# Adding twelve pairs of product halves on VectorE in a bilinear interaction kernel

## The diff under test

The fours of blocks 4 to 10 in the last part are 23; of every second one (12 fours, visits 217 to 265) VectorE adds the halves in place, right behind its multiplication for the second visit, and TensorE then leaves out the sum matmuls of that second visit. A semaphore tells TensorE that the addition is done; VectorE itself waits for its own multiplication before it adds. Batches, lags and everything else stay.

```diff
 ADDED_OF = {v: k for k, v in enumerate(ADDED)}
+
+EARLIER = [v for v in FOURS if 4 <= STEPS[VISITS[v][1][0]][1] < ADDED_FROM]
+OWN = [v for k, v in enumerate(EARLIER) if k % 2 == 0]
...
                 if PARTS[part][1] == HALF and MATE[s] is not None:
-                    if MATE[s] == 0 or v - 1 not in ADDED_OF:
+                    if MATE[s] == 0 or v - 1 not in ADDED_OF and v - 1 not in OWN:
                         queues[row // 32].append((v, f, k, row % 32 // 4 * 4, True))
...
+        own_added = sem("own_added")
...
                 added = [ADDED_OF[v] for v in visits if v in ADDED_OF]
+                own = [OWN.index(v) for v in visits if v in OWN]
+                if own:
+                    pe.wait_ge(own_added, own[-1] + 1)
                 if added:
                     pe.wait_ge(halves_added, added[-1] + 1)
...
                                   e, ALU.mult).then_inc(y_ready, 1)
+                if v - 1 in OWN:
+                    dve.wait_ge(y_ready, v + 1)
+                    dve.tensor_tensor(y[:, (v - 1) % Y_RING, :, :], y[:, (v - 1) % Y_RING, :, :], y[:, v % Y_RING, :, :],
+                                      ALU.add).then_inc(own_added, 1)
```

## What the kernel has to compute

```python
e = jnp.stack([tbl_0[ids[:, 0]], ..., tbl_39[ids[:, 39]]], axis=1)      # 1024 x 40 x 64
p, q = e[:, row], e[:, col]                                             # 780 pairs
z = jnp.einsum('bpk,epk,bpe->bp', p, kernel, q)                         # float32
h = jnp.concatenate([z, dense_ctx], axis=1)
h = jnp.maximum(h @ W_top1 + b_top1, 0.0)
h = jnp.maximum(h @ W_top2 + b_top2, 0.0)
y = h @ W_top3
```

## Baseline

| | before |
|---|---|
| time, median of 3 runs | 654.98 us (653.6 to 655.11) |
| time of the profiled execution | 655.31 us |
| span of the profile | 653.5 us |
| PE (TensorE matmul) busy | 618.8 us, 95% |
| DVE (VectorE) busy | 452.8 us, 69% |
| POOL (GpSimd) busy | 454.1 us, 69% |
| ACT (ScalarE) busy | 70.6 us, 11% |
| L596, VectorE's multiplication by `emb` | 390, 440.8 us |
| L425, the sums on TensorE | 2080 records, 173.4 us |
| L364, GpSimd's additions | 65, 151.8 us |

### Its profile

The page is one execution under the profiler, slowest core; times in us unless marked ns, Lnnn a source line. Parts: engine busy times, 40 slices in busy tenths (PEclk is TensorE's granted clock), DMA queues, the critical chain, the costliest instruction groups (busy, mean ns, idle before and its releaser), DMA issues.

```text
span 653.5 us, 11775 instructions
## 1 busy us (share of the span) xinstructions
PE 618.8 (95%) x4816; PEld 321.4 (49%) x4816; DVE 452.8 (69%) x405; ACT 70.6 (11%) x156; POOL 454.1 (69%) x389
## 2 busy tenths in 40 slices
PE   0579999999999999999999999999999999999997
PEld 0346767677666766677733333333333333324443
DVE  0246876788767876887777688889999999990000
ACT  1111011001021011001211110010010100001111
POOL 5777777777767777777777775269998999990000
PEclk9989999999999999999999999999999999999999
DMA  6124444444434444444543433213222222400000
GB/s 167 44 70 107 128 109 108 109 128 119 117 106 108 115 110 120 109 125 106 146 120 100 98 91 92 73 41 94 61 72 61 56 77 61 146 4 6 3 0 0
DMA packets 32899, 57.33 MB, mean 88 GB/s; under 512 B 9864, under 2 KB 10000, under 8 KB 32720
## 3 DMA queue, kind: packets, MB, share of 16 engines
q1 hardware_dynamic: 19152, 41.37, 21.0%
q0 software_dynamic: 10240, 10.51, 8.7%
q10 hardware_dynamic: 3456, 4.72, 2.6%
HBM read 51.58 MB, written 0.00 MB: 79 GB/s over the span
## 4 chain that ended last, share of the span: by engine, by line
PE 86%; POOL 8%; issue 3%; DVE 2%; DMA 1%; POOLq 0%; ACT 0%; DVEq 0%
PE prod L401 48%; PE zsum L425 24%; PE prod L445 5%; POOL raw L357 4%; POOL y L364 4%; PE turned L379 3%; DVE y L596 2%; PE prod L464 2%; PE prod L408 1%; PE turned L445 1%; PE zsum L445 1%; PE turned L464 1%; DMA raw<-tbl,idx 0%; DMA idx<-ids 0%; POOLq L235 0%
## 5 line engine op out<-in xcount | busy, mean ns | idle before, releaser
L596 DVE TENSOR_TENSOR y<-prod,emb 128x1024 f32<-128x1024 f32 (+1 forms) x390 | 440.8, 1190 | 127.6 <-PE prod L401 127.4
L357 POOL DMA_INDIRECT raw<-tbl,idx x320 | 302.1, 944 | 101.7 <-issue 95.7
L401 PE MATMUL prod<-emb,kw 64*128 64x256 f32 (+1 forms) x2280 | 363.0, 462 | 0.1
L401 PEld LDWEIGHTS prod<-emb,kw 64*128 64x128 f32 x2280 | 211.7, 188 | 134.3 <-issue 71.2
L425 PE MATMUL zsum<-y,cst 128*32 128x256 f32 (+1 forms) x2080 | 173.4, 438 | 3.4 <-DVE y L596 2.7
L364 POOL TENSOR_TENSOR y<-y 128x1024 f32<-128x1024 f32 x65 | 151.8, 2368 | 31.1 <-DVE y L596 31.0
L425 PEld LDWEIGHTS zsum<-y,cst 128*32 128x32 f32 x2080 | 64.0, 109 | 99.7 <-DVE y L596 41.5
L526 ACT COPY diag<-turned 64x256 f32<-64x256 f32 (+1 forms) x60 | 26.3, 438 | 331.9 <-PE turned L379 325.8
L379 PE MATMUL turned<-cst,raw 128*128 128x128 f32 x160 | 28.8, 297 | 26.8 <-DMA raw<-tbl,idx 26.0
L379 PEld LDWEIGHTS turned<-cst,raw 128*128 128x128 f32 x160 | 17.2, 145 | 51.6 <-issue 50.4
L445 PE MATMUL prod<-z,raw 128*128 128x512 f32 x72 | 31.4, 595 | 0.0
(11 more groups left out here) (20 smaller groups left out, 21.6 us busy)
## 6 DMA issues: line engine op xcount, KB each, us to landing
kw<-kstream SPq DMA_DIRECT2D x117, 320.0 KB
raw<-tbl,idx POOLq DMA_INDIRECT x320
emb<-emb ACTq DMA_DIRECT2D x72, 64.0 KB, 2.1
raw<-w SPq DMA_DIRECT2D x1, 1600.0 KB, 6.8
w_sb<-w SPq DMA_DIRECT2D x1, 512.0 KB, 6.0
z_rest<-z SPq DMA_DIRECT2D x32, 8.0 KB
z_rest<-dense_t SPq DMA_DIRECT2D x4, 64.0 KB, 5.7
idx<-ids SPq DMA_DIRECT2D x1, 160.0 KB, 2.7
```

Source lines behind the costliest of these rows:

```text
L357: pool.indirect_dma_start(raw[:, slot, i, EMBED * f:EMBED * (f + 1)], None, tables[field], bass.IndirectOffsetOnAxis(ap=idx[:, t, field:fi ...
L401: last = pe.matmul(acc[:, f, to], w[rows, :], emb_of[rows, kept(h, n), cols], start=True, stop=True, tile_position=(EMBED * f, 0))
L596: dve.tensor_tensor(y[:, v % Y_RING, :, used].rearrange("p f (k c) -> p f k c", k=two), prod[v % PRODS][:, :, used].rearrange("p f (k c) - ...
```

## Measured

Change in run time: +0.45%.

| | before | after |
|---|---|---|
| median of 5 runs each | 654.41 us (653.60 to 655.11) | 657.15 us (656.73 to 658.05) |
| ratio, 95% interval | | 1.0045 [1.003, 1.006] |
| time of the profiled execution | 655.31 us | 656.73 us |
| span of the profile | 653.5 us | 654.9 us |
| VectorE busy | 452.8 us | 467.2 us |

The kernel became slower by 2.7 us.

What follows compares the result with a forecast made beforehand. TensorE was taken to head the chain of waits where the additions land, GpSimd's additions to set the end. Costs of 1.6, 0.3 and 1.2 us made 3.1 us together; forecast 658.0 us, range 656.0 to 660.2.

Steps and rivals of the forecast that it cites:

- That the cut saves nothing: TensorE's sum matmuls: nothing gained, as four column groups run side by side; twelve records take 1.85 us, like sixteen.
- 34 rounds: TensorE's sum batches: every touched batch keeps its longest queue, so the count of 34 stays 34.
- What an addition costs VectorE: VectorE: an addition that first waits for the multiplication before it was estimated at 1.27 us.
- the addition in the run of six, TensorE waiting for VectorE throughout: VectorE's six multiplications from 365.35 us: the addition there costs about 1.2 us.
- four short stretches, VectorE's own path: Batches 59 to 65: VectorE's path becomes 5.9 us against 5.49 us, 0.4 us more on each of four, 1.6 us.
- three long stretches, the sums waiting for the addition: Stretches with a turn, batches 59 to 65: the sum waits about 0.1 us for each addition, 0.3 us.
- four additions in longer rests: The other four additions fall in VectorE's longer rests, with no cost counted.
- That nothing takes it back: Later part: VectorE starts once a product is there; from 559.23 us GpSimd's additions, fed by VectorE, set the end.
- The rival: VectorE's rests and three product banks swallow all additions; time stays at 655.3 us; chance of within 0.3% was 0.20.

## Afterwards

### Why the prediction was right

Some words for what follows. A four is two successive visits whose products hold halves of the same sums; the addition that the change brings follows VectorE's multiplication for the second of them. Where most of the additions stand, four visits make a batch: TensorE runs their products, 3.63 us, and then a batch of sums, 1.85 us, which reads products that VectorE finished earlier. From one batch to the next is a short stretch of 5.49 us, or a long one of 6.08 us where TensorE also turns (transposes) a block's embeddings. The touched stretch is the time from VectorE's first multiplications in the last part to the run of three behind the last addition, 92.83 us before the change (335.85 to 428.68 us).

**The main cause.** The kernel became 2.7 us slower (ratio 1.0045 [1.003, 1.006]) because VectorE got twelve additions of 1.23 us each, eight of them where they delayed TensorE's next products or sums, and because TensorE got nothing in exchange. One addition stands in a run of six multiplications without a rest and cost 1.34 us. Seven stand where VectorE rested only 0.87 or 1.46 us per four multiplications: the short stretches grew from 5.49 to 5.82 us, which is VectorE's own work, and the long ones by 0.13 to 0.15 us, because the sums waited for the addition. With VectorE's twelve instructions alone, and all sums kept, the touched stretch is 3.02 us longer than before; with the whole change 2.99 us; with the cut in TensorE's sums alone 0.10 us shorter, and the time's ratio is 1.0000 [0.999, 1.0011].

**That the cut saves nothing: right.** The prediction said that the sums run on four column groups side by side, and that each batch keeps its longest queue. TensorE executes 48 records less, and its batches take 1.85 to 1.91 us with 12 records, as with 16: 1.85 us before, 1.92 or 1.93 us behind an addition. Where 48 records were left out of six batches in pairs, so that no column group had a second matmul, each batch fell to 1.00 us and the kernel to 649.68 us (655.21 us before). The Trainium skill, page "TensorEngine Tiling (Array Packing)", section "Key Properties", says that tiles operate independently and can execute weight loads and matmuls in parallel. By that rule a batch ends with its fullest column group, and the traces agree: 1.85 us for two rounds, whether the second has four matmuls or two, and 1.00 us for one. The prediction counted 34 rounds before and after; by the kernel's own plan the twelve batches that the change touches have 27, before and after. The figure was wrong and what it was used for, that the number does not change, holds.

**What an addition costs VectorE: right.** It was estimated at 1.27 us with the wait for the multiplication ahead of it. In the trace, multiplication, addition and next multiplication start at 387.09, 388.35 and 389.50 us: 2.41 us where two multiplications in a run start 1.14 us apart, so 1.27 us more. The addition itself takes 1.231 us. The Trainium skill, page "VectorE: DVE Perf Modes", section "The TRN2 errata", gives (N + 151) / 0.96 ns for a float32 tensor_tensor addition of N elements per partition; for 1024 that is an estimate of 1224 ns, and the trace agrees.

**Where it costs: right in kind, the terms off, the sum close by luck.** The prediction had three terms with a cost and one without.

| term | predicted | measured in the trace |
|---|---|---|
| the addition in the run of six, TensorE waiting for VectorE throughout | 1.2 us | 1.34 us |
| four short stretches, VectorE's own path | 4 x 0.4 = 1.6 us | 0.33 + 0.32 + 0.32 + 0.27 = 1.24 us |
| three long stretches, the sums waiting for the addition | 3 x 0.1 = 0.3 us | 0.15 + 0.14 + 0.13 = 0.42 us |
| four additions in longer rests | 0 | 0; with these four alone the stretch keeps its length (92.82 us), ratio 0.9996 [0.9986, 1.0006] |
| sum | 3.1 us | 2.99 us (rounded terms: 3.00) |

The second term was too large because VectorE's path was summed with the full duration of the last multiplication, 1.2 us. From start to start that is 1.14 us too, and the trace has 5.82 us (387.09 us to the fourth start behind the addition, 392.91 us) against 5.49 us before. The errors of the terms, +0.14, -0.36 and +0.12 us, have opposite signs, and that the sum came out within 0.1 us is luck.

**What the prediction did not see.** It treated VectorE's path and the sums' wait as terms that add up stretch by stretch. They are coupled. Two kernels show it, each with six additions in the same six batches and with 24 records left out. With the addition for the second four of each batch, which ends 0.14 us ahead of the sums that use it, the touched stretch is 1.50 us longer than before. With the addition for the first four, two multiplications earlier, it is 0.57 us longer: VectorE then needs 11.66 us per pair of batches (one short and one long stretch), and the pair takes 11.74 us instead of 11.56 us. So for these six additions 0.93 us is the price of their place. With the second fours the chain of waits goes through the addition ("DVE y L608", "issue", "PE zsum L432"), and TensorE waits for it three times, 0.7 us in all; with the first fours the chain is TensorE alone. What part of the 0.93 us is not this wait but the order of VectorE's work was not isolated.

**That nothing takes it back: right.** From the run of three behind the last addition to the end both traces have 224.8 us. The rival, that VectorE's rests and the three PSUM buffers for products swallow all the additions (655.3 us), holds for four of the twelve only.

### What to carry to other kernels

- In this kernel, sum matmuls that run side by side on column groups cost by the longest queue. Before work is bought to spare some of them, count the rounds that are left: 48 records less were worth 0 us spread over the batches and 5.5 us when they emptied a round.
- An engine that is 75% busy (VectorE here, 30.6 of the 41 us from 371 to 412 us) has room only in its rests. Compare an instruction with each rest and with what waits for it: here four additions of 1.27 us cost nothing, one in a run without a rest cost 1.34 us, and seven beside rests of 0.87 or 1.46 us cost about 0.24 us each.
- Do not produce a result right ahead of its reader: the same number of additions in the same six batches cost 1.50 us there and 0.57 us two multiplications earlier.

### What the runs showed of the hardware that was not expected

VectorE's additions, which take both inputs from SBUF, hold up GpSimd's gather instructions, which the prediction did not speak of. GpSimd's timeline after:

```profile
342.07 0.94 POOL L361 DMA_INDIRECT raw<-tbl,idx  x1 [0.30 <-issue]
343.32 1.95 POOL L361 DMA_INDIRECT raw<-tbl,idx  x1 [0.30 <-issue]
...
371.29 1.61 POOL L361 DMA_INDIRECT raw<-tbl,idx  x1 [0.30 <-issue]
...
394.45 1.73 POOL L361 DMA_INDIRECT raw<-tbl,idx  x1 [0.30 <-issue]
```

and one of VectorE's additions beside them:

```profile
343.23 1.23 DVE L608 TENSOR_TENSOR y<-y 128x1024 f32<-128x1024 f32 x1
```

A gather takes 0.94 us otherwise. The additions beside these three end at 344.46, 372.08 and 395.37 us (343.23 + 1.23, 370.86 + 1.22, 394.14 + 1.23 us), and the gathers at 345.27, 372.90 and 396.18 us: each 0.81 or 0.82 us behind the end of an addition. Three more gathers of this trace are lengthened less (0.98 to 1.39 us) and also end 0.81 to 0.83 us behind an addition. All gathers together took 305.4 instead of 302.1 us. VectorE's multiplications, which take one input from PSUM, show no such thing: in the run with the cut alone the gathers beside the same stretch stay at 944 ns. The Trainium skill, page "GPSIMD Engine Reference", section "Key points", says that GpSimd shares its SBUF interfaces with VectorE and contends with VectorE instructions that have two SBUF inputs; the trace agrees.

It goes the other way too. One gather starts at 365.04 us, 0.04 us behind the addition in the run of six, and keeps its 0.94 us; that addition takes 1.29 us, where the other eleven take 1.22 or 1.23 us. The same shows with the maxima in place of the additions (366.62 us, 1.29 us long, gather at 366.65 us) and with the first fours' additions (389.95 us, 1.28 us long, gather at 389.97 us). These 0.06 us are most of the 0.07 us by which that addition cost more (1.34 us) than 1.27 us.

The longer gathers cost no time that the trace shows: GpSimd idles 15.59 us between its last gather and its first addition (15.10 us before), waiting for VectorE. What exactly the gather waits for was not isolated.
